# Attention probabilities turned through DRAM instead of on TensorE, with block-column reads in the order 0, 2, 1, 3

### What does this kernel compute?

```python
xn = layer_norm(x, norm_w, norm_b)
q = (xn @ q_w + q_b).reshape(Bx, Tx, H, -1)
k = (xn @ k_w + k_b).reshape(Bx, Tx, H, -1)
att = einsum('bnhl,bmhl->bnmh', q, k) + mask_term
att = softmax(att, axis=2)
v = ((xn @ v_w + v_b) * src_mask[:, :, None]).reshape(Bx, Tx, H, -1)
y = einsum('bnmh,bmhl->bnhl', att, v).reshape(Bx, Tx, Dx)
scale, shift = split(silu(emb) @ emb_w + emb_b)
h = layer_norm(y, sb_norm_w, sb_norm_b) * (1 + scale) + shift
out = x + silu(h) @ out_w + out_b
```

### Which lines change?

The probabilities of all steps but the last go the way of z and z2: ACT writes the exponentials in place into the score banks, DVE transposes 32 x 32 blocks of each head into p_blocks (128 x 2048), one DMA writes this 1 MB tile to DRAM, and four DMAs of 256 KB read it into p_turns. The last step still turns on TensorE, into four different banks. The four reads of probabilities, z and z2 are issued in the order 0, 2, 1, 3, and the moves of a step stand at the top of SyncE's next iteration. The modulation goes from DVE to ACT, and the order of work within a step is rearranged on each engine.

```diff
+        p_blocks = sb("p_blocks", [P, HPT * GT])
+        p_turns = sb("p_turns", [P, HPT * GT])
+        p_dram = nc.dram_tensor("p_dram", [P, HPT * GT], F32)
+        QUADS = (0, 2, 1, 3)
# SyncE
+            def put_probs(s):
+                sp.wait_ge(probs_blocked, HPT * (s + 1))
+                if s > 0:
+                    sp.wait_ge(p_moved, 64 * s)
+                sp.dma_start(p_dram[:, :], p_blocks[:, :]).then_inc(p_put, 16)
+
+            def move_probs(s):
+                if s > 0:
+                    sp.wait_ge(av_done, s)
+                sp.wait_ge(p_put, 16 * (s + 1))
+                for c in QUADS:
+                    sp.dma_start(p_turns[HD * c:HD * (c + 1), :].rearrange("p (a e) -> p a e", a=GB),
+                                 p_dram[:, :].rearrange("(a i) (c e) -> c i a e", a=GB, c=HPT)[c]).then_inc(p_moved, 16)
...
             for s in range(SEQS + 3):
+                if within(s - 1) and s - 1 < LAST:
+                    move_probs(s - 1)
+                if 0 <= s - 5 < SEQS - GB:
+                    move_z2(s - 5)
+                if ZD <= s + 6 < SEQS:
+                    move_z(s + 6)
...
+                if s < LAST:
+                    put_probs(s)
                 if s - 6 >= 0:
                     store(s - 6)
                 if 0 <= s - 4 < SEQS - GB:
                     put_z2(s - 4)
                 if ZD <= s + 7 < SEQS:
                     put_z(s + 7)
-                if 0 <= s - 4 < SEQS - GB:
-                    move_z2(s - 4)
-                if ZD <= s + 7 < SEQS:
-                    move_z(s + 7)
# TensorE
             def scores(s):
...
-                    pe.wait_ge(exp_done, HPT * s)
+                    pe.wait_ge(probs_blocked, HPT * s)
...
             def weigh(s):
...
-                pe.wait_ge(probsT_done, HPT * (s + 1))
+                if s < LAST:
+                    pe.wait_ge(p_moved, 64 * (s + 1))
...
# order of one step on TensorE (turn_probs(s, 0..3) gone from it):
# scores(s); q(s + 1); k(s + 1); weigh(s - 1); project_out(s - 6) 0..5;
# turn_y(s - 1); project_out(s - 6) 6..11; project_v(s + 4)
# ACT
+                into = score[h] if s < LAST else probs[h]
...
-                    last = act_fn(probs[h][:, cols], score[h][:, cols], ACT.Exp, ...
+                    last = act_fn(into[:, cols], score[h][:, cols], ACT.Exp, ...
+            def modulate_moved(n):
+                sc.wait_ge(z2_moved, 64 * (n + 1))
+                for k in range(KT):
+                    last = act_fn(u_half[part(n)][:, k * P:(k + 1) * P].rearrange("p (a n) -> p a n", a=GB), z2_turns[n % 2][:, :, k, :],
+                                  ACT.Identity, scale=mod_tab[:, k, n:n + 1], bias=mod_tab[:, KT + k, n:n + 1])
+                last.then_inc(u_done, 1)
# order of one step on ACT: keep_moved_z(s + 5); keep_h(s - 6); exponentials 0, 1;
# keep_q(s + 1); exponentials 2, 3; keep_k(s + 1); keep_y(s - 1); modulate_moved(s - 5); tanh(s - 5)
# DVE
+            def block_probs(s, h):
+                ve.wait_ge(exp_done, HPT * s + h + 1)
+                if s > 0 and h == 0:
+                    ve.wait_ge(p_put, 16 * s)
+                V.transpose(p_blocks[:, :].rearrange("p (c h b n) -> p h b c n", c=HPT, h=HPT, b=GB)[:, h, :, :, :],
+                            score[h][:, :].rearrange("p (b c n) -> p b c n", b=GB, c=HPT)).then_inc(probs_blocked, 1)
# order of one step on DVE: silu(s - 6); add_v(s + 3); maxima 0..3; split_moved_z(s + 5); block_probs 0;
# stats_z(s + 7); block_probs 1, 2, 3; divide_y(s - 1); stats_y(s - 1); then as before, without modulate_moved
```

More of the change, by code:

```diff
@@ L108, in cond_attention @@
         exp_sum = sb("exp_sum", [P, 2, HPT * GB])
-        probs = [sb(f"probs{h}", [P, GT]) for h in range(HPT)]
-        probsT = [sb(f"probsT{h}", [P, GT]) for h in range(HPT)]
+        p_blocks = sb("p_blocks", [P, HPT * GT])
+        p_turns = sb("p_turns", [P, HPT * GT])
+        p_dram = nc.dram_tensor("p_dram", [P, HPT * GT], F32)
+        probs = [p_blocks[:, h * GT:(h + 1) * GT] for h in range(HPT)]
+        last_probsT = [v[0][:, h, :] for h in range(HPT)]
         yT = sb("yT", [P, GT])
@@ L165, in cond_attention @@
         score_done, max_done, exp_done = (sem(n) for n in ("score_done", "max_done", "exp_done"))
+        probs_blocked, p_put, p_moved = sem("probs_blocked"), sem("p_put"), sem("p_moved")
         probs_turned, probsT_done, av_done, yT_kept, y_turned, rsum_done, y_done = (sem(n) for n in ("probs_turned", "probsT_done", "av_done", "yT_kept", "y_turned", "rsum_done", "y_done"))
@@ L230, in move_z @@
                 sp.wait_ge(z_put, 16 * (m - ZD + 1))
-                for c in range(HPT):
+                for c in QUADS:
                     sp.dma_start(z_turns[m % 2][HD * c:HD * (c + 1), :, :, :].rearrange("p a k n -> p a (k n)"),
@@ L371, in scores, with turn_last_probs @@
                 last.then_inc(score_done, 1)
-            def turn_probs(s, h):
-                pe.wait_ge(exp_done, HPT * s + h + 1)
+            def turn_last_probs(h, bank):
+                pe.wait_ge(exp_done, HPT * LAST + h + 1)
                 for b in range(GB):
                     cols = slice(b * P, (b + 1) * P)
-                    last = nc.tensor.transpose(bank_t[:, cols], probs[h][:, cols], ident[:, :])
+                    last = nc.tensor.transpose(bank[:, cols], probs[h][:, cols], ident[:, :])
                 last.then_inc(probs_turned, 1)
@@ L383, in weigh @@
                     pe.wait_ge(v_masked, GB * (g + 1))
-                pe.wait_ge(probsT_done, HPT * (s + 1))
+                if s < LAST:
+                    pe.wait_ge(p_moved, 64 * (s + 1))
+                else:
+                    pe.wait_ge(probsT_done, HPT)
+                turned = p_turns[:, :].rearrange("p (a h b n) -> p h b a n", a=GB, h=HPT, b=GB)
                 for b in range(GB):
@@ L387, in weigh @@
                     for h in range(HPT):
-                        last = mm(bank_y[HD * h:HD * (h + 1), cols], v[g % 2][:, b, t * P + HD * h:t * P + HD * (h + 1)],
-                                  probsT[h][:, cols], start=True, stop=True, tile_position=(0, HD * h))
+                        moving = turned[:, h, b, :, :] if s < LAST else last_probsT[h][:, cols].rearrange("p (a n) -> p a n", a=GB)
+                        last = mm(bank_y[HD * h:HD * (h + 1), cols].rearrange("p (a n) -> p a n", a=GB),
+                                  v[g % 2][:, b, t * P + HD * h:t * P + HD * (h + 1)], moving, start=True, stop=True, tile_position=(0, HD * h))
                 last.then_inc(av_done, 1)
@@ L469, in _ @@
                     turn_z(GB, bank_t)
-                if within(s - 1):
-                    pe.wait_ge(probsT_done, HPT * s - 1)
-                    turn_probs(s - 1, 3)
+                if s + 5 < ZD:
+                    pe.wait_ge(zT_done, s + 5)
+                    turn_z(s + 5, bank_t)
                 if within(s + 1):
@@ L483, in _ @@
                     project("q", s + 1)
+                    pe.wait_ge(v_added, min(s + 4, SEQS))
+                    project("k", s + 1)
+                if s == LAST:
+                    pe.wait_ge(out_added, s - 6)
+                    project_out(s - 6, bank_a)
+                    turn_last_probs(0, bank_t)
+                    pe.wait_ge(k_kept, SEQS)
+                    turn_last_probs(1, bank_b)
+                    turn_last_probs(2, score[0])
                 if within(s - 1):
@@ L487, in _ @@
                     weigh(s - 1)
[L488 to L506, removed]
+                if s == LAST:
+                    turn_last_probs(3, score[1])
+                if within(s - 6) and s != LAST:
                     if within(s + 1):
                         pe.wait_ge(q_kept, s + 2)
-                    elif s == SEQS - 1:
-                        pe.wait_ge(out_added, s - 6)
                     else:
                         pe.wait_ge(out_added, s - 6)
-                    project_out(s - 6, bank_a, 0, 4)
+                    project_out(s - 6, bank_a, 0, 6)
                 if s in (1, 3):
@@ L518, in _ @@
                     embed_parts(s // 2)
[L519 to L525, removed]
+                if within(s - 1):
+                    turn_y(s - 1)
+                if within(s - 6) and s != LAST:
+                    project_out(s - 6, bank_a, 6, 6)
                 if s in (1, 3):
                     embed_sum(s // 2)
-                if within(s):
-                    pe.wait_ge(probsT_done, HPT * s + 2)
-                    turn_probs(s, 2)
                 if within(s + 4):
@@ L575, in exponentials @@
                 sc.wait_ge(max_done, HPT * s + h + 1)
+                if s == LAST and h == 0:
+                    sc.wait_ge(p_put, 16 * LAST)
+                into = score[h] if s < LAST else probs[h]
                 for b in range(GB):
@@ L578, in exponentials, with keep_last_probs @@
                     cols = slice(b * P, (b + 1) * P)
```

(63 more changed lines are left out.)

### What did one profiled run look like?

How to read it: one execution, slowest core, us unless ns; L and a number is a source line. 1 busy time by engine, 2 the same in 40 slices (tenths; PEclk the granted TensorE clock), 3 DMA queues, 4 the chain that set the end, 5 groups by cost and what they waited for, 6 DMA issues and landing times.

```text
span 575.6 us, 12359 instructions
## 1 busy us (share of the span) xinstructions
PE 545.6 (95%) x4515; PEld 425.9 (74%) x4515; DVE 408.3 (71%) x969; ACT 342.7 (60%) x1301; POOL 156.5 (27%) x149
## 2 busy tenths in 40 slices
PE   1999999989999999999999999999999999999677
PEld 1677776777778778777778777777777877787555
DVE  5755666668788777777778777777778665777593
ACT  1715676556666677665556567666556666677531
POOL 3131001123332223333333223323333111312245
PEclk9899999999999999999999999999999999999879
DMA  8641143012333333443333333343332212122313
GB/s 250 241 147 38 36 150 93 19 58 74 108 120 111 111 108 110 129 132 129 100 107 117 120 108 98 127 132 129 110 97 95 86 58 72 42 93 89 111 38 109
DMA packets 53603, 60.46 MB, mean 105 GB/s; under 512 B 5976, under 2 KB 30616, under 8 KB 53544
## 3 DMA queue, kind: packets, MB, share of 16 engines
q1 hardware_dynamic: 53272, 59.57, 31.6%
q0 software_dynamic: 160, 0.07, 0.0%
q10 hardware_dynamic: 112, 0.03, 0.0%
HBM read 38.63 MB, written 21.02 MB: 104 GB/s over the span
## 4 chain that ended last, share of the span: by engine, by line
PE 91%; DVE 4%; ACT 2%; DMA 1%; POOL 1%; issue 1%; ACTq 0%; DVEq 0%
PE bank_b L302 31%; PE bank_a L302 30%; PE bank_t L377 10%; PE score L360 6%; PE bank_y L388 6%; PE bank_y L395 3%; PE score L369 1%; DMA yT<-in_mask_BxS_ff_dram 1%; PE bank_t L339 1%; DVE probsT L815 1%; PE bank_a L449 1%; PE bank_t L302 1%; POOL zT_lo L717 1%; POOL res L713 1%; DVE y L843 1%
## 5 line engine op out<-in xcount | busy, mean ns | idle before, releaser
L579 ACT ACTIVATE probs<-score,neg_max 128x128 f32<-128x128 f32 x512 | 180.3, 381 | 0.0
L579 ACT ACTIVATION_READ_ACCUMULATOR probs<-score,neg_max 128x1 f32 x512 | 113.2, 221 | 0.0
L681 POOL TENSOR_TENSOR rstd<-var,minus_half 128x1 f32<-128x1 f32 (+1 forms) x37 | 27.6, 745 | 236.0 <-DVE var L775 184.7
L377 PE MATMUL bank_t<-ident,probs 128*128 128x128 f32 x512 | 79.2, 277 | 5.0 <-DVE probsT L815 4.3
L810 DVE TENSOR_REDUCE neg_max<-score 128x4 f32<-128x512 f32 x128 | 79.3, 680 | 2.8 <-PE score L369 2.6
L377 PEld LDWEIGHTS bank_t<-ident,probs 128*128 128x128 f32 x512 | 60.2, 140 | 28.2 <-issue 9.3
L686 POOL TENSOR_TENSOR v<-v,mask_tab 128x512 f32<-128x512 f32 x32 | 42.1, 1316 | 129.8 <-DVE v L804 129.8
L585 ACT ACTIVATE probsT<-bank_t 128x512 f32<-128x512 f32 x64 | 38.0, 594 | 63.5 <-PE bank_t L377 63.5
L597 ACT ACTIVATE hT_hi<-late 128x512 fp32r<-128x512 f32 x30 | 19.0, 633 | 88.0 <-DVE late L867 88.0
L815 DVE COPY probsT<-bank_t 128x512 f32<-128x512 f32 x64 | 44.2, 691 | 24.5 <-PE bank_t L377 24.5
L302 PE MATMUL bank_a<-zT_hi,wq_hi 128*128 128x512 f32 x128 | 54.1, 422 | 0.0
(11 more groups left out here) (163 smaller groups left out, 1079.5 us busy)
## 6 DMA issues: line engine op xcount, KB each, us to landing
late<-z_dram SPq DMA_DIRECT2D x152, 64.0 KB, 1.9
z<-in_x_dram SPq DMA_DIRECT2D x32, 256.0 KB, 2.8
res<-in_x_dram SPq DMA_DIRECT2D x32, 256.0 KB, 3.0
out_dram<-res SPq DMA_DIRECT2D x32, 256.0 KB, 2.0
z_dram<-late SPq DMA_DIRECT2D x28, 256.0 KB, 2.0
z_dram<-z_blocks SPq DMA_DIRECT2D x20, 256.0 KB, 2.0
late<-in_L_cond_emb_w_dram SPq DMA_DIRECT2D x2, 2048.0 KB, 8.0
z_turns<-z_dram SPq DMA_DIRECT2D x40, 64.0 KB, 1.9
```

Of the source, the lines that this page charges most:

```text
L377: last = nc.tensor.transpose(bank_t[:, cols], probs[h][:, cols], ident[:, :])
L579: last = act_fn(probs[h][:, cols], score[h][:, cols], ACT.Exp, bias=neg_max[:, s % 2, c:c + 1], accum_out=exp_sum[:, s % 2, c:c + 1])
L681: nc.gpsimd.tensor_tensor(rstd[:, cols], var[:, cols], minus_half[:, cols], ALU.pow).then_inc(rstd_done, count)
```

### How fast was the old version?

| what | before |
|---|---|
| time, median of 3 (lowest to highest) | 575.45 us (574.85 to 577.57) |
| profiled execution: its own time, its span | 577.51 us, 575.6 us |
| granted TensorE clock, mean | 0.988 |
| busy: PE, DVE, ACT, POOL | 545.6 us (95%), 408.3 (71%), 342.7 (60%), 156.5 (27%) |
| chain that ended last: PE, DVE, ACT, DMA | 91%, 4%, 2%, 1% |
| window 240 to 342 us (102 us): PE, DVE, ACT busy | 102.00, 78.73, 65.54 us |
| window 240 to 342 us: DMA share, rate | 0.35, 113 GB/s |
| exponentials (L579): start to start of one 128 x 128 piece | 0.34 us |
| DVE add_out to block_z, start 325.99 to end 328.97 | 2.98 us |

### What did the forecast say?

TensorE's 16.06 us step was to give way to a loop across engines near 14.8 us: 1.25 us saved in some 31 steps, 39 us, less 2 us for the last step, giving 538 us, range 522 to 561.

### Did it help?

The kernel now needs 5.1% more time.

| what | before | after |
|---|---|---|
| time, median of 4 (lowest to highest) | 576.44 us (574.85 to 577.57) | 607.22 us (602.32 to 612.22) |
| ratio, 95% interval | | 1.0508 (1.043 to 1.0586): slower |
| span of the profiled execution | 575.6 us | 606.8 us |
| first scores to last scores (31 steps) | 492.0 us | 517.5 us |
| last scores to the end | 46.8 us | 52.9 us |

The account below looks back on a forecast made before the run.

Parts of the forecast that it names:

- What TensorE is spared: In each middle step of 16.06 us, removing four turns of the probabilities saves TensorE 1.91 us, leaving 14.15 us.
- Transposing blocks on DVE: On DVE, four block transposes near 0.71 us each replace two copies and four modulations; its 12.4 us stays about 12.4.
- The loop of the engines at 14.8 us: Step period from maxima round to maxima: 14.0 us without hand-offs, near 14.8 us with six of 0.1 to 0.2 us.
- 39 had been summed: Gain over the middle of the run: 1.25 us saved in some 31 steps, 39 us.
- some 2 us of margin: Probabilities' DMA: writing and reading 1 MB take 4 to 5 us each; reads land some 2 us before the weighing.
- the prediction's rate: DMA price for the probabilities, taken from a 2 MB load in large pieces that landed in 8.0 us.
- reads queued behind the puts and loads: Rival: late reads make the weighing wait 1.6 us in every step, about 588 us; slower was given 0.10.
- less 2 us: Last step: its turns stand open before its weighing, costing 2 us of the 39 us saved.

### Why was the prediction wrong?

The prediction was 538 us (522 to 561), faster with a chance of 0.85; the kernel took 607.22 us, 1.0508 times the time before.

**What TensorE is spared: nearly right where the clock stayed up.** Taking the four turns out of the step was to save 1.91 us a step and leave 14.15. In plain middle steps TensorE was busy 14.4 us of what had been 16.1. Over the whole span its busy time fell only from 545.6 to 514.5 us, not by 31 times 1.91 (59 us), in part because in the middle steps where its clock fell it was busy 15.9 to 17.3 us. Transposing blocks on DVE was priced at 0.71 us each and took 0.711.

**The loop of the engines at 14.8 us: the right size in a plain step, but in part by luck.** The sum ran over maxima, exponentials, kept q, k and y, turn of y, half an output projection, and DVE's work from the addition of the output to block z. With only a quarter of the data in each read of the probabilities, so that most of them are left out, a middle step took 14.7 us. The chain of that kernel has no output projection between the kept y and its turn (1.4 us of the sum), and it has DVE's division and statistics of y, 1.9 us that the sum left out; and hand-offs took some 0.1 us, not 0.6 to 1.2. These misses cancel. Nor does the sum hold in every step. Every fourth takes 16.4 us, since the moments of y and a power on POOL of 1.03 us stand in that loop, and the kernel before hid them under TensorE's work (16.1 us in every middle step). Over all 31 steps that kernel's loop took 467.8 us against 492.0 before: 24 us gained where 39 had been summed; of the first seven steps, 114.8 us before, only 3 us went.

**The step that failed: the reads, "some 2 us of margin".** The writing and the reading of 1 MB were each put at 4 to 5 us, after a 2 MB load that landed in 8.0 us, and the reads were taken to be issued near the start of the step. The write landed in 4.8 us by the median of all and in 5.8 in the middle (240 to 376 us), and the reads did not wait for it there: issued at 316.56 us, it had landed 3 us before they were issued at 325.69. The reads are what was mis-sized. In one step read from the trace they go out at 308.16 us, 1.2 us behind the start of the scores, the fourth is issued 1.4 us after the first, and it lands 5.91 us after its own issue: 7.3 us for 1 MB, until 315.46. TensorE was ready at 314.15. In every fourth step they go out 2.85 us behind the start of the scores instead of 1.2. A margin of 2 us became a wait of 0.7 to 3.5 us in the middle steps, 51.9 us in all.

**The main cause: narrow reads on full DMA engines, inside a closed loop.** Each of the four reads fills 32 partitions, in pieces of 2 KB. While they run the 16 DMA engines are 96 to 100% busy and move 224 to 229 GB/s; while the 1 MB write in rows of 8 KB over 128 partitions runs, they move 377 GB/s at a busy share of 95%. Nor do the reads have the engines to themselves: in their 7.3 us 1.67 MB move, 1.05 MB of them these reads, the rest small reads and writes of z and z2 and loads of x. The same bytes, read at the same place in the queue and in pieces of 2 KB but over 128 partitions, bring the kernel to 570.18 us: 37 us less, and just faster than before (ratio 0.9913, 0.9879 to 0.9947). That kernel does not turn the probabilities across blocks, and the rest of its traffic is unchanged. Pieces of 8 KB into 32 partitions bring it to 588.59 us. A quarter of the bytes gives back 47 us (560.49 us), the shape alone 37. So the prediction's rate, taken from a load over all partitions, did not hold for these reads. The Trainium skill (SBUF — State Buffer, section "Door 1: The DMA port swizzle") says that partitions 0 to 63 reach eight of the sixteen ports of SBUF and 64 to 127 the other eight, and gives 218 GB/s as the most for 0 to 31; by that rule the spread reads should gain and the alternating order too. The runs agree in direction, all transfers of the window counted: 215 to 218 GB/s with the reads in the order 0, 1, 2, 3 (ratio 1.0748), 224 to 229 with 0, 2, 1, 3 (1.0508), 255 to 260 with reads over 128 partitions (0.9913). That ports are the reason, no trace shows.

**Why late reads cost so much.** They are not merely late, they close a loop: reads, weighing, half an output projection, turn of y, DVE's tail, block z, write of z, and behind it in SyncE's program the next reads. A us more in the reads is a us more in every turn. With the turn of that loop at 15.6 us in a plain step, it is still shorter than the 16.1 us of before; the loss comes from what the kernel before did not have. Every fourth step has the moments of y in the loop, and the reads behind them go out 1.65 us later, so that the wait before the weighing grows to 3.1 us and more. After waits of about 2 us and more TensorE's clock often fell to 1.2 GHz: the two costs meet in the same steps, and steps of 18 to 20.7 us lie among those of 15.6. Read from the trace, the stretch from weighing to turn of y is over 3.4 us instead of 2.5 in ten steps, 15 us in all. The length of the wait does not decide it alone: with the reads spread over 128 partitions a wait of 3.04 us was followed by a stretch of 2.51 us at a granted clock of 1.00. Matmuls without use in the wait halved this in the trace, but the time, 603.96 us, is not told apart from 607.22; how much of the loss the clock makes on its own stays open.

**The rival, "reads queued behind the puts and loads", 588 us,** was the right side. Its wait of 1.6 us in every step is what the trace shows on average (51.9 us in 31 steps), but it came on top of a base of 538 us, and the kernel whose weighing waits for no read in the middle steps took 560.49 us. Its remedy is not the queue alone: with the reads issued ahead of the two small writes the kernel took 628.44 us, since SyncE then stood still for the 5.34 us of the large write, and the small write behind the reads took 5.27 us instead of 2.0.

**The last step, "less 2 us": mis-sized.** The part behind the last scores grew by 6.1 us, from 46.8 to 52.9. The turns of the probabilities in front of the last weighing, the reason given, are the smaller part: it starts 15.4 us behind the last scores instead of 13.9. In the last pass the first half of an output projection stands ahead of the turn of y, and waits for POOL's low parts. From the start of the last weighing to the turn of y it was 8.1 us (569.30 to 577.36) against 2.4 before. TensorE's timeline there (start us, us):

```profile
569.30 1.66 PE L419 MATMUL bank_y<-v 128*32 128x128 f32 x32 [1.07 <-DVE y L857]
574.66 0.77 PE L328 MATMUL bank_a<-wo_hi,hT_hi 128*128 128x512 f32 x1 [3.71 <-POOL hT_lo L745]
...
577.36 1.06 PE L426 MATMUL bank_y<-ident,yT 128*128 128x128 f32 x4
```

The account of the spans: 25.5 us more in the 31 steps, 6.1 us more behind them, 0.4 us less ahead of them, together 31.2 us.

### What carries over to other kernels?

Price a DMA by its shape, from a row with the same partitions and pieces, and not by its bytes: here each of four reads landed in 4.9 us into 32 partitions and in 3.7 us over 128. Count what else runs on the engines in that stretch, not only the transfer itself. When work moves from a full engine to a DMA, draw the whole loop, issuing engine and the waits ahead of it in program order included, and add the steps that come only every few turns. Taking work from the engine that is always busy also takes its cover away: small waits behind it come to light, and its clock may fall.

### What did the runs show of the hardware?

- Reads of 256 KB into 32 partitions, DMA engines full, all transfers of the window counted: 215 to 218 GB/s in the order of blocks 0, 1, 2, 3 and 224 to 229 GB/s in the order 0, 2, 1, 3; the kernel's ratio went from 1.0748 (1.0695 to 1.0801) to 1.0508 (1.043 to 1.0586) by the order alone. With the same reads over 128 partitions it was 255 to 260 GB/s, and with rows of 8 KB into 32 partitions 232 to 240.
- A small transfer behind large reads pays for them: a 256 KB write landed in 5.4 us instead of 2.0, reads of 64 KB in 4.8 instead of 1.9.
- After 3.06 us without a matmul the granted clock was 0.69 in the next 3 us and 0.81 in the 4 us after that, and came back to 1.00; the kernel with its reads over 128 partitions, whose waits in the middle were 2.2 us or less, kept 1.00 from 240 to 342 us, where the changed kernel had 0.97.
